# The bonus of a time-mix stage: added by VectorE at the eviction, or by TensorE through an identity product

**Profiler page.** How to read it: one execution, slowest core, us unless ns; L and a number is a source line. 1 busy time by engine, 2 the same in 40 slices (tenths; PEclk the granted TensorE clock), 3 DMA queues, 4 the chain that set the end, 5 groups by cost and what they waited for, 6 DMA issues and landing times. The chain is left out here.

```text
span 3827.7 us, 79506 instructions
## 1 busy us (share of the span) xinstructions
PE 3514.8 (92%) x30112; PEld 3073.2 (80%) x30112; DVE 2399.9 (63%) x4217; ACT 1458.7 (38%) x2693; POOL 1292.4 (34%) x1155
## 2 busy tenths in 40 slices
PE   5888868999995999999999999999999997999996
PEld 4777756666663899999999999999899996777775
DVE  4666637777873555555555555555655554888886
ACT  2333323344442433344443443344443332444443
POOL 1222216777773222222222222222222221333433
PEclk8999988999997999999999999999999999999998
DMA  2111110000002011121111211112111112111110
GB/s 82 33 33 33 36 52 17 16 25 22 19 19 74 31 33 33 38 85 43 33 33 33 81 41 33 44 33 66 56 33 33 33 40 64 33 37 43 32 43 18
DMA packets 174262, 151.76 MB, mean 40 GB/s; under 512 B 51712, under 2 KB 169312, under 8 KB 174048
## 3 DMA queue, kind: packets, MB, share of 16 engines
q1 hardware_dynamic: 169376, 144.49, 12.7%
q10 hardware_dynamic: 4800, 6.10, 0.5%
HBM read 121.19 MB, written 29.36 MB: 39 GB/s over the span
## 5 line engine op out<-in xcount | busy, mean ns | idle before, releaser
L1896 DVE TENSOR_TENSOR x_oT_lo<-psum,x_oT_hi 128x512 fp32r<-128x512 f32 x256 | 177.1, 692 | 254.1 <-ACT x_oT_hi L1765 254.1
L1759 ACT COPY x_pT<-psum 64x256 f32<-64x256 f32 x256 | 94.2, 368 | 621.8 <-PE psum L2002 617.2
L1687 POOL TENSOR_TENSOR x_pn<-x_sc,x_rs 128x512 f32<-128x512 f32 x128 | 134.5, 1051 | 575.4 <-DVE x_rs L1870 575.4
L1744 ACT ACTIVATE x_qT<-psum,x_bq_scaled 128x256 f32<-128x256 f32 x512 | 215.0, 472 | 159.8 <-PE psum L1924 159.8
L160 PE MATMUL psum<-l_wproj,l_act 128*128 128x256 f32 x1024 | 229.6, 382 | 29.7 <-ACT l_act L409 14.9
L1736 ACT ACTIVATE x_kT<-psum,cols 128x256 f32<-128x256 f32 x512 | 215.0, 471 | 104.7 <-PE psum L1924 103.1
L160 PEld LDWEIGHTS psum<-l_wproj,l_act 128*128 128x128 f32 x1024 | 191.9, 190 | 67.4 <-ACT l_act L409 21.3
L2016 PE MATMUL psum<-x_pT,x_v 128*128 128x128 f32 x2048 | 239.0, 275 | 1.7 <-DVE x_pT L1889 1.7
L2016 PEld LDWEIGHTS psum<-x_pT,x_v 128*128 128x128 f32 x2048 | 234.2, 192 | 2.1 <-issue 1.9
L1855 DVE TENSOR_REDUCE x_mx<-psum 128x8 f32<-128x520 f32 x128 | 88.8, 694 | 231.8 <-PE psum L1981 231.8
L906 POOL TENSOR_TENSOR l_m<-l_rT,l_st 128x512 f32<-128x512 f32 x128 | 189.8, 1502 | 91.4 <-DVE l_st L1168 72.1
(11 more groups left out here) (268 smaller groups left out, 9098.5 us busy)
## 6 DMA issues: line engine op xcount, KB each, us to landing
x_ctxT<-in_ctxT SPq DMA_DIRECT2D x64, 256.0 KB, 2.7
scratch<-l_outt SPq DMA_DIRECT2D x32, 256.0 KB, 2.2
l_x_in<-scratch SPq DMA_DIRECT2D x32, 256.0 KB, 2.7
l_x_res<-scratch SPq DMA_DIRECT2D x32, 256.0 KB, 3.2
x_x_in<-scratch SPq DMA_DIRECT2D x32, 256.0 KB, 3.0
cross_part<-x_outt SPq DMA_DIRECT2D x32, 256.0 KB, 2.6
x_x_res<-cross_part SPq DMA_DIRECT2D x32, 256.0 KB, 3.4
x_x_in<-cross_mid SPq DMA_DIRECT2D x32, 256.0 KB, 3.2
```

The source lines that it names most:

```text
L1687: nc.gpsimd.tensor_tensor(pn[t][:], sc[t][:, :, 0:S], rs[:, t, :].unsqueeze(2).to_broadcast([P, H, S]), ALU.mult).then_inc(p_ready, 1)
L1744: nc.scalar.activation(qT[:, h, :], bank(PS, 4 + h // 2, [2, T])[:, h % 2, :], ACT.Identity, bias=bq_scaled[:, hs, h:h + 1], scale=SCALE). ...
L1759: nc.scalar.copy(dst, src).then_inc(pT_ready[1], 1)
L1896: nc.vector.tensor_tensor(oT[1][part], bank(PS, (5, 6, 7, 0)[n], [4, P]), oT[0][part].bitcast(F32), ALU.subtract).then_inc(o_lo, 1)
```

**Timings so far.**

| what | before |
|---|---|
| time, median of 3 runs | 3830.62 us |
| the profiled execution: its time, its span | 3829.59 us, 3827.7 us |
| busy in the whole span: TensorE, VectorE, ScalarE, GpSimd | 3514.8, 2399.9, 1458.7, 1292.4 us |
| 640 to 1140 us, inside the stage: TensorE, VectorE, ScalarE, GpSimd busy | 466.50, 396.12, 206.88, 374.88 us of 500 |
| the same: granted TensorE clock, DMA share | 0.95, 0.06 |
| one turn, 789.76 to 827.20 us: TensorE, VectorE, ScalarE, GpSimd busy | 34.75, 29.82, 15.44, 28.21 us of 37.44 |

**Reference program.**

```python
def step(s, rkvw):
    r_t, k_t, v_t, w_t = rkvw
    a = k_t[..., :, None] * v_t[..., None, :]
    out = jnp.einsum('bhi,bhij->bhj', r_t, u * a + s)
    s = a + w_t[..., :, None] * s
    return (s, out)
_, out = jax.lax.scan(step, s0, rkvw)
...
og = out.reshape(b, l, h, s_)
m = og.mean(-1, keepdims=True)
va = ((og - m) ** 2).mean(-1, keepdims=True)
og = ((og - m) / jnp.sqrt(va + 1e-05)).reshape(b, l, e) * gn_w + gn_b
x1 = x + og * g @ Wo.T
```

**Modification.** The identity matmul and its wait for the bonus go; the first matmul of each gather half now starts its part of bank 2. ScalarE's copy of bank 2 goes. VectorE has a new step `gathered` that adds the bonus to bank 2 and writes the sum to SBUF. The step lists of GpSimd, ScalarE, VectorE and TensorE are put in another order; the lists of VectorE and TensorE are shown, the others told below:

```diff
@@ scalar
-            def gathered(i):
-                act_e.wait_ge(gat1_ps, i + 1)
-                act_e.wait_ge(cen_ps, i)
-                s.copy(og[:], bank(PS, 2, [2, T])).then_inc(og_ready, 1)
@@ vector
             def bonus_out(i):
                 dve.wait_ge(ruk_ps, i + 1)
                 dve.wait_ge(v_ready, i + 1)
-                dve.wait_ge(gat0_ps, i)
+                dve.wait_ge(og_ready, i)
...
+            def gathered(i):
+                dve.wait_ge(gat1_ps, i + 1)
+                dve.wait_ge(bonus_ready, i + 1)
+                dve.wait_ge(cen_ps, i)
+                v.tensor_tensor(og[:], bank(PS, 2, [2, T]), bonus[:], ALU.add).then_inc(og_ready, 1)
...
             pr.staggered(dve, [
-                (1, product(0)), (1, product(1)), (1, scan(0)), (2, shift), (1, bonus_out),
-                (2, shifted_in), (1, product(2)), (1, scan(1)), (1, scan(2)), (0, group_norm),
-                (0, normalised), (1, product(3)), (2, mix(0)), (2, mix(1)), (2, mix(2)),
-                (2, mix(3)), (1, product(4)), (2, mix(4)), (0, back_norm),
-                (0, back_statistics), (1, scan(3)), (1, scan(4)), (1, product(5)),
-                (3, front_norm), (1, product(6)), (0, back_key), (0, back_receptance),
-                (1, scan(5)), (1, scan(6)), (1, product(7)), (1, scan(7)), (2, bonus_in),
-                (1, gate), (0, ffn_out)])
+                (1, product(0)), (1, product(1)), (0, gathered), (1, scan(0)), (2, shift),
+                (1, bonus_out), (2, shifted_in), (1, product(2)), (1, scan(1)), (1, scan(2)),
+                (1, product(3)), (0, group_norm), (0, normalised), (2, mix(0)), (2, mix(1)),
+                (2, mix(2)), (1, product(4)), (2, mix(3)), (2, mix(4)), (0, back_norm),
+                (0, back_statistics), (1, product(5)), (1, scan(3)), (1, scan(4)),
+                (3, front_norm), (0, back_key), (1, product(6)), (0, back_receptance),
+                (1, scan(5)), (1, scan(6)), (1, product(7)), (1, scan(7)), (1, gate),
+                (2, bonus_in), (0, ffn_out)])
@@ tensor, gather(jh)
                     if jh == 0:
                         pe.wait_ge(sd_ready, i)
-                        pe.wait_ge(bonus_ready, i + 1)
-                        nc.tensor.matmul(bank(PS, 2), pr.ident,
-                                         bonus[:].rearrange("p j t -> p (j t)"),
-                                         start=True, stop=False)
...
-                                m[:, JQ * jh + jq, c, :], start=False,
-                                stop=(jh == 1 and c == DC - 1))
+                                m[:, JQ * jh + jq, c, :], start=(c == 0), stop=(c == DC - 1))
...
             pr.staggered(pe, [
                 (0, gather(1)), (2, front_turn), (0, centre), (1, spread(2)), (0, variance),
                 (2, shift_in), (2, mix), (1, spread(4)), (2, mix_last), (0, out_projection),
-                (2, key), (1, gate), (2, decay_in), (2, receptance), (0, back_turn),
-                (1, spread(6)), (2, decay_out), (1, gather(0)), (0, ffn_in), (2, value),
+                (1, gate), (2, decay_in), (2, key), (2, receptance), (0, back_turn),
+                (2, decay_out), (1, spread(6)), (1, gather(0)), (0, ffn_in), (2, value),
                 (0, ffn_gate), (2, spread(0)), (0, ffn_out), (2, bonus_in)])
```

More of the change, by code:

```diff
@@ L947, in _ @@
             pr.staggered(pool, [
[L948 to L951, removed]
+                (2, front_edge), (3, clear_following), (1, read_out(0)), (1, read_out(1)),
+                (1, read_out(2)), (0, back_edge), (0, gate), (2, mixed(0)), (2, mixed(1)),
+                (2, mixed(2)), (2, mixed(3)), (0, back_norm), (1, read_out(3)),
+                (1, read_out(4)), (0, back_shift), (2, late_setup), (3, front_norm),
                 (1, read_out(5)), (1, read_out(6)), (2, initial), (1, read_out(7)),
@@ L1086, in _ @@
             pr.staggered(act_e, [
[L1087 to L1090, removed]
+                (1, decay), (2, front_turned), (0, square), (0, deviation), (1, receptance),
+                (2, shift_tanh), (0, group_norm), (1, gate), (2, decay_in),
+                (0, back_normalise), (0, back_turned), (2, decay_out), (1, late_setup),
+                (0, ffn_in), (3, front_normalise), (2, value), (2, key), (0, ffn_gate)])
         @block.vector
```

**Effect.** Run time went down by 0.61%.

| | before | after |
|---|---|---|
| time, median of 6 runs each | 3831.51 us | 3807.85 us (3806.40 to 3812.01) |
| ratio, with its 95% interval | | 0.9939 (0.9926 to 0.9952) |
| the profiled execution: its time, its span | 3829.59, 3827.7 us | 3808.84, 3806.7 us |
| mean length of 14 trips, from one store of the stage to the next | 37.59 us | 35.94 us |

The change makes the kernel 0.61% faster, by 23.7 us. The stores of the time-mix stage show where: from the first store to the fifteenth pass 526.3 us before (657.40 to 1183.70) and 503.2 us after (657.61 to 1160.78), 23.1 us less.

A forecast was written before the change was run, and what follows sets the result against it. TensorE was taken to bound the time-mix stage. Per trip -1.06, +1.0 and perhaps +0.2 us gave near +0.15 us, about 2 us over 16 trips; 2 us more for clock drops: 3835 us, range 3808 to 3858 us.

The forecast's parts named there:

- The identity product, 1.06 us of TensorE's path: Time-mix stage: removing TensorE's identity product, after which the next matmuls start 1.06 us later, saves 1.06 us a trip.
- the 0.2 us more in the feed-forward part: Time-mix trip: the feed-forward part perhaps waits 0.2 us more for the output projection's chain.
- VectorE's add, 0.3 us late: Early in the trip: a new 0.69 us VectorE pass, 0.48 us of it in an existing wait, leaves some 0.3 us.
- The output projection about 1.0 us later: Fourth product ahead of the reciprocal delays the gated tile, so the projection starts about 1.0 us later; TensorE's freed wait returns.
- Carrying that delay in full to the end of the trip: Trip sum: the projection's delay counted as the full +1.0 us, giving near +0.15 us a trip, about 2 us for 16.
- The clock: TensorE idles about 1 us longer ahead of the projection; 2 us added for longer clock drops in a few trips.
- The price of a drop, 1.8 us: Output projection's eight matmuls: 3.67 us at the low clock against 1.89 us elsewhere, so 1.8 us each.
- The outcome named for a vanishing dip: If the clock dip at the output projection vanished, the kernel would take about 3803 us; held less likely than slower.
- The strongest way to end slower: Clock stays low for a second stretch in every trip, 1.8 us each, 28 us, at 3861 us; slower overall 0.35.

**Why the prediction was wrong.**

The main cause of the 23.7 us is a shorter turn of TensorE in the time-mix stage; a smaller part is that fewer turns lose TensorE's clock. Both kernels were also run with four matmuls a trip that do nothing, in TensorE's waits, so that no steady trip drops. The stage, from its first store to its fifteenth:

| | before | after | difference |
|---|---|---|---|
| as it is | 526.3 us | 503.2 us | 23.1 us |
| with the waits filled, no steady trip with a drop | 506.2 us | 491.2 us | 15.0 us |
| so lost to drops | 20.1 us | 12.0 us | 8.1 us |

So the shorter turn is worth 15.0 us: some 12.5 us in 13 trips, which go from 36.01 to 35.05 us while they are steady, and 2.5 us in the last. The clock is worth 8.1 us. The whole kernels with the waits filled took 3805.32 and 3789.31 us, 16.0 us apart. Where the turn got shorter, the starts of TensorE's steps show, all in turns at full clock, in us:

| kernel | second gather half to output projection | to the transpose of x1n | to the feed-forward's first product | to the next gather half | turn |
|---|---|---|---|---|---|
| before, waits filled | 13.00 | 9.02 | 4.76 | 9.23 | 36.01 |
| the bonus on VectorE, old step order | 13.17 | 9.02 | 3.94 | 9.22 | 35.35 |
| the new step order, bonus on TensorE | 13.57 | 8.21 | 4.71 | 9.23 | 35.72 |
| the change: both | 13.73 | 8.22 | 3.88 | 9.23 | 35.06 |

The move of the bonus saves 0.66 us and the new order 0.29 us; together they save 0.95 us, so in turns at full clock the two simply add up. The prediction's sum was -1.06 us for the identity product, +1.0 us for a later projection and +0.2 us in the feed-forward part, near +0.15 us a trip, and 2 us in all for longer drops of the clock.

- **The identity product, 1.06 us of TensorE's path: right**, as is the 0.2 us more in the feed-forward part: a wait of 0.16 us for the input of its first product. The third piece is 0.88 us shorter. Half of the product put back lengthened a trip at full clock from 35.05 to 35.45 us, close to its 0.53 us less that wait.
- **VectorE's add, 0.3 us late: about right.** The figure was given as 0.69 less 0.48 us, which is 0.21. TensorE waits 0.32 us for the add and starts the centring 0.2 us later.
- **The output projection about 1.0 us later: right in kind, mis-sized.** The reciprocal starts 0.75 us later in the turn (8.64 us behind the gather half in place of 7.89), the projection 0.73 us, and TensorE's wait of 1.04 us for VectorE's fourth product, which the new order frees, came back as waits of 0.95 and 0.57 us.
- **Carrying that delay in full to the end of the trip: wrong, and the step that cost most.** The prediction stopped at the projection. Behind it the new order gave 0.80 us back, so the later projection costs nothing at the end of the turn: at full clock, with its waits filled, the kernel before still waits 0.64 us for the second norm (x1n), and the changed kernel doesn't. One reason is that this norm's chain got shorter: before, a tiny GpSimd instruction of it ran beside VectorE's scans and took 1.22 us; after, a product stands ahead of the scans, and it took 0.22 us. With the bonus on VectorE in the old order it took 1.10 us, and TensorE waited 0.64 us there too. What the other moved steps add to this (on ScalarE, `gate` and `decay_in` now stand ahead of the norm's last step too), no run parts. So the sum is 0.73 - 0.80 - 0.88, a trip 0.95 us shorter (0.7 us where both have a drop), not 0.15 us longer: 15.0 us of the stage.
- **The clock: wrong as well.** 2 us were added for longer drops, and a vanishing drop was held less likely "since the waits move and don't go". The waits indeed didn't go: 1.15 and 1.04 us before, 1.15, 0.95 and 0.57 us after. Yet about half of the drops went, and 8.1 us came back. In the changed kernel two trips in a row with the same waits differ, one of 35.05 us at full clock, the next of 36.75 us; with the identity product put back, unused and 12 us further on, every steady trip of the profiled execution dropped, and the kernel took 3828.19 us, a ratio of 1.0001 to the kernel before. So the waits are needed for a drop but don't decide it alone; with the same waits more trips dropped the longer the trip was. That it hangs on where the waits fall in time would fit this, but is argued, not shown.
- **The price of a drop, 1.8 us: too high for the kernel before.** It was taken from the projection's matmuls alone. A drop cost 1.43 us there, since part of it stood in the wait for x1n, and 1.70 us in the changed kernel, where that wait is gone. The outcome named for a vanishing dip, about 3803 us, comes near the measured 3807.85 us by luck: about half of the drops went, and most of the gain is the shorter turn.

By the Trainium skill, page "TensorE: Matmul & The Clock Gate", section "What's actually happening", the monitor that sets the clock is free-running and doesn't start anew with the kernel. That agrees with like stretches that lose the clock in one trip and keep it in the next, as measured here in trips of 36.75 and 35.05 us by turns; the monitor itself no run here shows.

The strongest way to end slower, a second low stretch in every trip, didn't come in the changed kernel. With the bonus on VectorE in the old step order it did come in some trips (38.36 us at a clock of 0.91), and that kernel gained nothing clear (3821.56 us, ratio 0.9991, 0.9982 to 1.0001). The new order alone took 3815.03 us (ratio 0.9975). The move and the new order are both needed for the measured gain; why the old order with the move drops for longer, the runs don't settle.

**What to carry to other kernels.**

A delay on a chain counts only for what is left of it after the next wait that it meets, so follow it to the end of the turn. Where TensorE's clock drops once in every turn of a loop, price a change in two sums, one for a turn at full clock and one for the drops, and don't assume that the drops stay as they are: here, in the profiled executions, 1.06 us of work in a turn decided between a drop in every second turn and one in each. Don't subtract the price of a drop in one kernel from a turn of another, either: a wait behind the drop hides part of it, 1.43 us here against 1.70 us. A kernel with its waits filled shows the turn at full clock directly. It pays to look for the waits that let the clock fall before anything is removed; four idle matmuls a trip brought the kernel before from 3826.63 to 3805.32 us, nearly as much as the whole change.

**What the runs showed of the hardware.**

Adding work made both kernels faster: four matmuls more in each trip took the changed kernel's stage from 503.2 to 491.2 us, and that of the kernel before from 526.3 to 506.2 us, since they kept the clock at its upper level in the steady trips (a granted clock of 1.00 in each).

The same code also runs at several lengths: the kernel with the new step order alone took 3813.60 us at a mean clock of 0.973 and 3831.18 us at 0.969. So a trace of one execution can mislead about the median: in the long one the stage was 5.4 us shorter than in the kernel before, and the time was lost behind it.

A GpSimd instruction on 128x2 elements took 0.22 us beside VectorE's product, which reads one operand from PSUM, and 1.22 us beside a scan, which reads both from SBUF. By the Trainium skill, page "SBUF — State Buffer", section "SBUF: two separate sides", a VectorE instruction with two SBUF inputs and a GpSimd instruction that reads SBUF shut each other out for the whole of an instruction; the trace agrees, as the 1.22 us ran to about the middle of the 2.37 us of two scans that had begun 0.04 us earlier, where the first of them ends.
